# The last query piece behind the first scores, and the shared experts' gate and up products from float32r parts

## The chip, the cores and the metric

The kernel runs on one core of a Trainium2 chip. The time is that of one execution on the device in microseconds, taken as the median of several runs. Lower is better.

## The reference

Two layers work on 2048 tokens of 256 features and a context of 1601 rows:

```
x = x + cross_attention_16_heads(layernorm(x), ctx, mask)     # layer 0
x = x + mixture(layernorm(x))                                 # layer 0
x = x + sigmoid_attention(layernorm(x), ctx)                  # layer 1
x = x + ternary_feed_forward(layernorm(x))                    # layer 1

mixture: logits = t @ gate_w; two of 16 experts a token, 320 slots an expert;
         out = routed experts + mean over 2 shared experts of
               (silu(t @ sw1) * (t @ sw3)) @ sw2              # 256 -> 512 -> 256
```

Everything is float32.

## The kernel before

The kernel runs in stages, each with its own buffers; within a stage five engine programs run side by side and meet at semaphores. The order of the work of each engine is written out in the program.

**Attention of layer 0** (`project_and_attend`). The heads go in four groups of four, the queries in four blocks of 512: 16 steps. Scores are products of three-part rows (float32r high and low parts, with mask and maximum as extra rows) in `k_aug` and `q_aug`. A step has 13 key tiles; for each tile TensorE makes two pairs of score banks (`score`, L535), ScalarE exponentiates them (L714), and TensorE weighs the values into the bank `acc` (`weigh`, L549). Ahead of a step its row maxima have to be known: TensorE makes products into three ring banks (`max_chunk`, L503 and L510) and VectorE reduces each (L749 and L753). A step carries 52 such entries for the steps to come; the last 18 entries of a step's list (`LEAD`) belong to the step after next. The entries "rows" and "sums" in between turn the maxima and the sums of the probabilities.

Before step 0 the list of entries -1 runs while the projections are made: `FILLS` lists transposes of the normalised tokens ("turn"), projection pieces of 512 columns ("piece", L476: a float32 product in two parts, one for each chunk of 128 features), placements ("lay") and values. `LATE` spreads their parts over the entries. A piece is rounded to its float32r high part by ScalarE (L676), VectorE subtracts it for the low part (`split_piece`, L729), and SP stores both to DRAM. The last six pieces are queries; their parts are spread over the 18 entries of the lead. All fills use the four banks of `scores` in turn, and before the first score TensorE waits for all of them to be free (`wait_freed`):

```python
            for n in range(len(FILLS) - 3, len(FILLS) + 1):
                wait_freed(n)
            pe.wait_ge(max_placed, 32)
            for pair in range(2):
                score(0, 0, pair)
```

**Shared experts and routing** (`route_and_share`). Prologue: VectorE takes statistics and normalises four groups of four tiles (L884, L887, L899), TensorE transposes each group in two fills (L1051) into the four banks of `gu`, ScalarE copies them to `tokT` (L1136). The gate product (L1058) puts four token blocks side by side in columns. Then come the `EVENTS`: 32 units "up" (four token blocks, two shared experts of four feature tiles each), and a "down" for each block, which comes two units into the next block. A unit (L1078) makes the gate half and the up half, two chunks each, into one of two bank pairs of `gu`; ScalarE applies silu (L1146), VectorE multiplies into `hidden` (L1170), and unit n waits for the product of unit n-2. "down" (L1092) sums eight products a token tile, VectorE adds the result (L1175).

Routing runs beside it on VectorE, bound to events: `finish_gates` after unit 0, `best_gate` after units 1 and 2, `order_keys` and `lay_keys` after units 3 and 4, `take_keys` after unit 6 (L1228). Then 32 rounds of a binary search for each expert's capacity: VectorE counts (L1236), a small product sums over partitions (L1068), VectorE steps the candidate (L1246, L1247). There is a round after each half unit and eight in a "down". Round 16 begins with `lower_keys`; after round 32 come `rank`, `place` and `address`, then the sums of the next layer's weights (L1697) and its ternary weights, nine steps (`TERNARY_AT`). POOL scatters tokens to expert slots (L1037) once the addresses are there, into a DRAM region that SP has filled with zeros (L1022).

## Time and profile before

| | |
|---|---|
| median of 3 runs | 1362.98 us (1362.74 to 1363.07) |
| profiled execution | 1361.13 us |
| its span, first to last instruction | 1358.1 us |
| mean granted TensorE clock | 0.959 of 2.4 GHz |
| TensorE products, weight loads | busy 1245.3 us, 701.6 us |
| VectorE, ScalarE, POOL | busy 822.0 us, 692.8 us, 118.3 us |
| attention of layer 0, from its first scores | 95.5 to 646 us |
| shared experts and routing | 647.5 to 851.4 us |

Products are pipelined, so the busy time of one overlaps the next; starts that follow one another tell the pace. A float32 product shows as two records. The engine in brackets of a timeline line is the one that ended the idle time before it.

### The profile page before, as it was taken

The numbers are of one execution on the slowest core, as the hardware profiler recorded it, in microseconds if no ns is written. First come the engines' busy times: TensorE is split into PE (matmuls) and PEld (weight loads), VectorE is DVE, ScalarE is ACT, GpSimd is POOL, SyncE is SP. The second block draws the span as 40 slices with busy tenths as digits, with TensorE's granted clock in tenths as the row PEclk, the third lists the DMA queues.
The fourth block names the chain that finished last, engine by engine and source line by source line (L and its number), as shares of the span: only waits on it lengthen the run. The fifth ranks groups of instructions, "written<-read, shape, count | busy, mean of one in ns | idle before, by whom it ended". The sixth has DMA issues, their size and how long they took to land. (4 is left out here: it accounts for less than half of the span.)

```text
span 1358.1 us, 21365 instructions
## 1 busy us (share of the span) xinstructions
PE 1245.3 (92%) x8155; PEld 701.6 (52%) x8156; DVE 822.0 (61%) x1701; ACT 692.8 (51%) x949; POOL 118.3 (9%) x127
## 2 busy tenths in 40 slices
PE   6999999999999999999699999899999977999656
PEld 3544444444444444443355565576777755788425
DVE  4878999999999999980655542111111145322697
ACT  4337777777777777779311001122222214455495
POOL 3300000000000000000000072000000054000200
PEclk8898999999999999999799999899999997999878
DMA  6481000000000000000810021444444244000001
GB/s 204 79 218 29 13 10 11 11 11 13 13 14 13 13 14 13 2 2 2 329 53 1 0 90 35 160 156 158 163 144 167 91 71 65 1 0 1 20 0 62
DMA packets 55886, 83.35 MB, mean 61 GB/s; under 512 B 8829, under 2 KB 35453, under 8 KB 55294
## 3 DMA queue, kind: packets, MB, share of 16 engines
q1 hardware_dynamic: 51660, 73.05, 17.3%
q0 software_dynamic: 3072, 8.39, 3.1%
q8 instruction: 55, 0.90, 0.3%
q10 hardware_dynamic: 1074, 0.79, 0.2%
q14 instruction: 25, 0.20, 0.1%
HBM read 57.23 MB, written 24.25 MB: 60 GB/s over the span
## 5 line engine op out<-in xcount | busy, mean ns | idle before, releaser
L749 DVE TENSOR_REDUCE max_part<-ring 128x1 f32<-128x512 f32 x768 | 478.8, 684 | 39.9 <-PE ring L503 38.1
L714 ACT ACTIVATE probs<-scores 128x1024 f32<-128x1024 f32 (+1 forms) x416 | 421.2, 1026 | 103.7 <-PE scores L535 93.0
L535 PE MATMUL scores<-q_aug,k_aug 52*128 52x512 f32 (+1 forms) x832 | 290.6, 458 | 2.8 <-DVE parts L729 1.8
L503 PE MATMUL ring<-k_aug,q_aug 50*128 50x512 f32 x768 | 282.0, 456 | 3.7 <-DVE k_aug L743 1.9
L549 PE MATMUL acc<-probs,values 128*32 128x256 f32 (+1 forms) x3328 | 266.8, 393 | 2.4 <-ACT acc_sb L702 0.5
L503 PEld LDWEIGHTS ring<-k_aug,q_aug 50*128 50x128 f32 x768 | 119.6, 187 | 165.2 <-DVE max_part L749 126.5
L1552 DVE TENSOR_TENSOR ehidden<-esilu,egu 128x320 f32<-128x320 f32 x64 | 31.2, 487 | 205.6 <-ACT esilu L1515 205.6
L1456 PE MATMUL egu<-slot_rowsT,ew 128*128 128x320 f32 x512 | 143.3, 439 | 2.4 <-DMA ew<-in_ew 2.4
L549 PEld LDWEIGHTS acc<-probs,values 128*32 128x32 f32 (+1 forms) x3328 | 66.5, 108 | 132.8 <-issue 82.5
L535 PEld LDWEIGHTS scores<-q_aug,k_aug 52*128 52x128 f32 (+1 forms) x832 | 116.0, 182 | 21.5 <-ACT probs L714 13.2
L1078 PE MATMUL gu<-tokT,sw_sb 128*128 128x512 f32 x256 | 118.7, 609 | 4.4 <-DVE hidden L1170 4.3
L1456 PEld LDWEIGHTS egu<-slot_rowsT,ew 128*128 128x128 f32 x512 | 97.8, 192 | 44.5 <-issue 6.7
L1845 PE MATMUL o_bank<-v,z 128*128 128x256 f32 (+1 forms) x416 | 104.8, 379 | 0.0
L1146 ACT ACTIVATE silu<-gu 128x512 f32<-128x512 f32 x32 | 19.0, 597 | 145.0 <-PE gu L1078 141.4
L1515 ACT ACTIVATE esilu<-egu 128x320 f32<-128x320 f32 x64 | 28.0, 438 | 116.6 <-PE egu L1456 116.6
L1845 PEld LDWEIGHTS o_bank<-v,z 128*128 128x128 f32 (+1 forms) x416 | 72.4, 190 | 6.2
L1078 PEld LDWEIGHTS gu<-tokT,sw_sb 128*128 128x128 f32 x256 | 46.9, 193 | 55.5 <-issue 47.5
L1467 PE MATMUL ey_bank<-ew,ehidden 128*128 128x256 f32 x256 | 59.5, 385 | 3.7 <-DVE ehidden L1552 2.7
L434 POOL TENSOR_TENSOR x_tok<-x_tok,head_out 128x256 f32<-128x256 f32 x16 | 11.8, 735 | 572.7 <-DVE head_out L783 572.7
L1092 PE MATMUL y_bank<-sw_sb,hidden 128*128 128x256 f32 x256 | 58.5, 383 | 2.4 <-DVE hidden L1170 1.4
L1774 POOL DMA_INDIRECT got<-slots_out,fetch x32 | 34.0, 1062 | 280.9 <-SPq L1719 271.4
L1467 PEld LDWEIGHTS ey_bank<-ew,ehidden 128*128 128x128 f32 x256 | 47.3, 190 | 11.9 <-issue 4.4
(252 smaller groups left out, 1226.1 us busy)
## 6 DMA issues: line engine op xcount, KB each, us to landing
ew<-in_ew SPq DMA_DIRECT2D x48, 512.0 KB, 4.6
q_aug<-q_parts SPq DMA_DIRECT2D x90, 64.0 KB, 2.3
slots_in<-zeros SPq DMA_DIRECT2D x4, 1280.0 KB, 15.2
q_parts<-parts SPq DMA_DIRECT2D x8, 512.0 KB, 5.5
slot_rows<-slots_in SPq DMA_DIRECT2D x32, 128.0 KB, 4.1
slots_out<-y_sb SPq DMA_DIRECT2D x32, 128.0 KB, 1.8
k_aug<-k_parts SPq DMA_DIRECT2D x18, 200.1 KB, 6.9
k_parts<-parts SPq DMA_DIRECT2D x6, 512.0 KB, 5.3
```

The lines of the kernel that those rows point to most:

```text
L503: last = pe.matmul(b[:, :], q_aug[at:at + ROWS_MASKED, slot, pair, qt * P:(qt + 1) * P], k_aug[at:at + ROWS_MASKED, HG // 2 * g + pair, k ...
L535: last = pe.matmul(scores[pair][0:rows, par, :], k_aug[at:at + ROWS_ALL, HG // 2 * g + pair, t * P:t * P + rows], q_aug[at:at + ROWS_ALL, ...
L549: last = pe.matmul(acc[HEAD_PE * h:HEAD_PE * (h + 1), cols], values[0:rows, g, t, h, :], probs[slot][0:rows, h, cols], start=(t == 0 and h ...
L714: act.activation(probs[slot][0:rows, 2 * pair:2 * pair + 2, :], scores[pair][0:rows, :, :], ACT.Exp, scale=SCORE_SCALE).then_inc(score_fre ...
L749: dve.tensor_reduce(part[:, qt, 2 * pair + par, k:k + 1], b[:, :], AX.X, ALU.max).then_inc(ring_free, 1)
L1078: last = pe.matmul(gu[n % 2][:, j, :], w[:, s, c, f * P:(f + 1) * P], tokT[:, c, blk * BANK:(blk + 1) * BANK], start=(c == 0), stop=(c == ...
L1092: last = pe.matmul(y_bank[tt % 2][:, 0:D], hidden[blk % 2][:, u, tt * P:(tt + 1) * P], sw2[:, s, f, :], start=(u == 0), stop=(u == UB - 1))
L1456: last = pe.matmul(gu[f % 2][:, j, 0:CAP], w[i][:, c, f * P:(f + 1) * P], rowsT[i][:, c, :], start=(c == 0), stop=(c == DC - 1))
L1467: last = pe.matmul(y_bank[t][:, 0:D], hidden[i][:, f, t * P:(t + 1) * P], w2[i][:, f, :], start=(f == 0), stop=(f == FC - 1))
L1552: dve.tensor_tensor(hidden[i][:, f, :], silu[f % 2][:, :], gu[f % 2][:, 1, 0:CAP], ALU.mult).then_inc(h_done, 1)
L1774: pool.indirect_dma_start(out=got[k][:, t, :], out_offset=None, in_=slots_out_dram[:, :], in_offset=bass.IndirectOffsetOnAxis(ap=route["fe ...
L1845: last = pe.matmul(o_bank[tt][:, 0:D], z[i][0:rows, t, tt * P:(tt + 1) * P], v[0:rows, t, :], start=(t == 0), stop=(t == KT - 1))
```

## The change

The last piece of queries (`LAST_FILL`) leaves `LATE`. TensorE makes it after the first two pairs of scores, into the bank `acc`, which is not used before the first weighing; ScalarE rounds it after the first two exponentials, VectorE splits it after the entry with index 3 of step 0. Each pair of first scores waits for the fills of its own two banks. `projection_part`, `take_fill` and `split_piece` take their bank from `fill_bank`.

In the shared experts the transposed tokens are kept as float32r high and low parts: ScalarE's copy rounds, VectorE subtracts (`take_low`), and a bank is free after that. The weights sw1 and sw3 are loaded into the space of `hidden[1]`, rounded by ScalarE (`round_weights`) and subtracted by VectorE (shared expert 0) and POOL (shared expert 1). A half unit is high x high, high x low and low x high for both chunks; low x low is left out. The gate product takes both token parts as float32 products. The zeros are a tile of 128 columns that the DMA repeats.

```diff
-            spread(parts_of(range(BEFORE_LEAD, len(FILLS))), len(CHUNKS), LEAD // 2)
+            spread(parts_of(range(BEFORE_LEAD, len(FILLS) - 1)), len(CHUNKS), LEAD // 2)
...
+        LAST_FILL = len(FILLS) - 1
+        def fill_bank(n):
+            return acc if n == LAST_FILL else bank_of_scores[(n - LAST_FILL) % 4]
+        SPLIT_LAST_AT = 3
...
-                if part in (None, 0):
+                if part in (None, 0) and n < LAST_FILL:
                     wait_freed(n - 3)
...
                     if t == 0:
+                        if it == 0:
+                            wait_freed(LAST_FILL + 1)
                         pe.wait_ge(acc_free, it + 1)
...
-            for n in range(len(FILLS) - 3, len(FILLS) + 1):
-                wait_freed(n)
             pe.wait_ge(max_placed, 32)
             for pair in range(2):
+                for n in range(2 * pair, 2 * pair + 2):
+                    wait_freed(LAST_FILL - 3 + n)
                 score(0, 0, pair)
+            for part in range(DC):
+                projection_part(LAST_FILL, part)
...
+                    if it == t == 0:
+                        take_fill(LAST_FILL)
...
+                    if it == 0 and n == SPLIT_LAST_AT:
+                        split_piece(LAST_FILL)
...
-        tokT = m.sb("tokT", [P, DC, N])
-        sw1, sw3 = (m.sb(n, [P, SHARED, DC, F]) for n in ("sw1_sb", "sw3_sb"))
+        tok_hi, tok_lo = (m.sb(n, [P, DC, N], F32R) for n in ("tok_hi", "tok_lo"))
+        sw_lo = [m.sb(n, [P, SHARED, DC, F], F32R) for n in ("sw1_sb", "sw3_sb")]
+        sw_hi = [m.sb(n, [P, SHARED, DC, F], F32R) for n in ("sw1_hi", "sw3_hi")]
...
-        zeros = m.sb("zeros", [P, 2560])
+        zeros = m.sb("zeros", [P, D // 2])
...
+        def split_weight(engine, s, w):
+            low, high, raw = (x.rearrange("p c f -> p (c f)") for x in (sw_lo[w][:, s], sw_hi[w][:, s], sw_raw[w][s]))
+            engine.tensor_tensor(low, raw, high.bitcast(F32), ALU.subtract).then_inc(t_free, 1)
...
+            pool.wait_ge(t_free, SW_AT + 2)
+            for w in range(2):
+                pool.wait_ge(tok_rounded, SW_AT + 2 + w + 1)
+                split_weight(pool, 1, w)
             pool.wait_ge(zero_out, 16 * (SLOTS * D // (P * 2560)))
...
             for c in range(DC):
+                for part in (tok_hi, tok_lo):
+                    for j in range(BLOCKS):
+                        last = pe.matmul(small[GATE_PE * j:GATE_PE * (j + 1), :], gate_w[:, c, :],
+                                         part[:, c, j * BANK:(j + 1) * BANK].bitcast(F32),
...
-                for j, w in enumerate((sw1, sw3)):
-                    for c in range(DC):
+                for j in range(2):
+                    if blk == 0 and f == 0:
+                        pe.wait_ge(tok_rounded, SW_AT + 2 * s + j + 1)
+                        pe.wait_ge(t_free, SW_AT + 2 * s + j + 1)
+                    products = [(w[j], tok, c) for c in range(DC) for w, tok in ((sw_hi, tok_hi), (sw_hi, tok_lo), (sw_lo, tok_hi))]
+                    for i, (w, tok, c) in enumerate(products):
                         last = pe.matmul(gu[n % 2][:, j, :], w[:, s, c, f * P:(f + 1) * P],
-                                         tokT[:, c, blk * BANK:(blk + 1) * BANK], start=(c == 0), stop=(c == DC - 1))
+                                         tok[:, c, blk * BANK:(blk + 1) * BANK], start=(i == 0), stop=(i == len(products) - 1))
...
+            round_weights(0)
             act.wait_ge(gated, 1)
             act.activation(logitsT[:, :], small[:, :], ACT.Copy).then_inc(gated_copied, 1)
+            round_weights(1)
...
+            def take_low(g):
+                for f in range(DC * g, DC * (g + 1)):
+                    dve.wait_ge(tok_rounded, f + 1)
+                    cols = slice(g * BANK, (g + 1) * BANK)
+                    dve.tensor_tensor(tok_lo[:, f % DC, cols], gu[f % 4 // 2][:, f % 2, :], tok_hi[:, f % DC, cols].bitcast(F32),
+                                      ALU.subtract).then_inc(t_free, 1)
+
+            norm.on_vector(dve, x_tok, before=lambda g: take_low(0) if g == NORM_GROUPS - 1 else None)
+            for g in range(1, NORM_GROUPS):
+                take_low(g)
+            for w in range(2):
+                dve.wait_ge(tok_rounded, SW_AT + w + 1)
+                split_weight(dve, 0, w)
```

## Rows read from the trace of the kernel before

**Rows 1.** Windows, start of the attention body: us, busy time by engine, PEclk, DMA share, GB/s
```profile
95.60:109.20 13.60, 12.85 (x66) 6.03 (x66) 7.08 (x12) 7.87 (x8) 0.00 (x0) 0.50 0.80 131
109.20:122.00 12.80, 12.80 (x128) 5.35 (x124) 12.22 (x21) 9.89 (x11) 0.00 (x0) 1.00 0.00 1
```

**Rows 2.** Timeline, end of the lead: start us, us, engine, line, out<-in, [idle before]
```profile
93.16 0.50 PE L503 MATMUL ring<-k_aug,q_aug 50*128 50x512 f32 x1
...
94.37 0.74 DVE L729 SCALAR_TENSOR_TENSOR parts<-scores,bq_col,parts 128x512 fp32r<-128x512 f32 x1
...
95.47 1.15 PE L535 MATMUL scores<-q_aug,k_aug 52*128 52x512 f32 x4 [1.81 <-DVE parts L729]
...
98.63 3.68 DVE L749 TENSOR_REDUCE max_part<-ring 128x1 f32<-128x512 f32 x6 [3.52 <-PE ring L503]
```

**Rows 3.** Windows of the shared-expert stage, from its first unit to its end
```profile
664.74:692.50 27.76, 25.87 (x69) 11.33 (x66) 16.12 (x38) 7.35 (x11) 0.00 (x0) 1.00 0.72 271
692.50:756.80 64.30, 62.82 (x236) 39.10 (x235) 36.87 (x153) 6.88 (x12) 0.00 (x0) 1.00 0.00 1
756.80:787.10 30.30, 26.81 (x88) 16.12 (x87) 19.25 (x46) 1.79 (x3) 4.08 (x4) 0.94 0.04 13
787.10:851.40 64.30, 62.48 (x211) 39.34 (x209) 18.23 (x27) 6.57 (x11) 31.36 (x28) 1.00 0.17 60
```

**Rows 4.** Timeline, TensorE, units of the last token block
```profile
814.74 20.76 PE L1078 MATMUL gu<-tokT,sw_sb 128*128 128x512 f32 x48
```

**Rows 5.** Timeline, search rounds: TensorE and VectorE
```profile
727.10 0.38 PE L1068 MATMUL small<-cnt,const 128*128 128x1 f32 x2 [1.48 <-DVE r L1236]
...
738.01 0.68 DVE L1170 TENSOR_TENSOR hidden<-silu,gu 128x512 f32<-128x512 f32 x1
...
738.84 0.28 PE L1068 MATMUL small<-cnt,const 128*128 128x1 f32 x2
...
739.16 0.16 DVE L1246 TENSOR_SCALAR inc<-small 128x1 f32<-128x1 f32 x1 [0.47 <-PE small L1068]
...
739.95 0.08 DVE L1236 DVE_READ_ACCUMULATOR r<-lo,cand 128x1 f32 x1
```

**Rows 6.** Timeline around the second weight sum
```profile
781.79 5.31 PE L1078 MATMUL gu<-tokT,sw_sb 128*128 128x512 f32 x8 [2.51 <-DVE hidden L1170]
...
784.53 2.28 DVE L1697 TENSOR_REDUCE w_abs<-ff_w 128x1 f32<-128x2048 f32 x1
```

**Rows 7.** Timeline, TensorE: float32r products in a row, two places of the kernel
```profile
21.01 0.63 PE L487 MATMUL scores<-parts,sel_k 128*128 128x512 f32 x2
...
35.54 0.73 PE L487 MATMUL scores<-parts,sel_k 128*128 128x512 f32 x2
...
36.20 0.50 PE L503 MATMUL ring<-k_aug,q_aug 50*128 50x512 f32 x1
...
1128.79 0.28 PE L1835 MATMUL l_bank<-q_rest,kT 128*128 128x256 f32 x1
...
1129.49 0.27 PE L1835 MATMUL l_bank<-q_rest,kT 128*128 128x256 f32 x1
```

**Rows 8.** Timeline, end of the stage's prologue
```profile
658.60 1.38 DVE L899 TENSOR_SCALAR ln_normed<-x_tok,ln_meanvar,ln_rstd 128x256 f32<-128x256 f32 x4
...
662.24 0.60 ACT L1136 ACTIVATE tokT<-gu 128x512 f32<-128x512 f32 x1 [0.26 <-PE gu L1051]
...
662.89 1.92 PE L1058 MATMUL small<-tokT,gate_w_sb 128*32 128x512 f32 x16 [0.69 <-ACT tokT L1136]
```

**Rows 9.** Page, costliest groups: ScalarE's exponentials, POOL's additions
```profile
L714 ACT ACTIVATE probs<-scores 128x1024 f32<-128x1024 f32 (+1 forms) x416 | 421.2, 1026 | 103.7 <-PE scores L535 93.0
...
L434 POOL TENSOR_TENSOR x_tok<-x_tok,head_out 128x256 f32<-128x256 f32 x16 | 11.8, 735 | 572.7 <-DVE head_out L783 572.7
```

**Rows 10.** Timeline, units 3 to 6 and the product of unit 3
```profile
677.81 14.36 PE L1078 MATMUL gu<-tokT,sw_sb 128*128 128x512 f32 x32 [0.55 <-DVE hidden L1170]
...
683.82 0.69 DVE L1170 TENSOR_TENSOR hidden<-silu,gu 128x512 f32<-128x512 f32 x1
```

More of the change, by code:

```diff
@@ L136, in project_and_attend @@
         acc = m.ps("acc", [P, BANK])
-        bank = [scores[i // 2][:, i % 2, :] for i in range(4)]
+        bank_of_scores = [scores[i // 2][:, i % 2, :] for i in range(4)]
         x_in = [m.sem(f"x_in{g}") for g in range(NORM_GROUPS)]
@@ L454, in projection_part @@
             def projection_part(n, part=None):
-                b = bank[n % 4]
+                b = fill_bank(n)
                 kind = FILLS[n][0]
-                if part in (None, 0):
+                if part in (None, 0) and n < LAST_FILL:
                     wait_freed(n - 3)
@@ L668, in take_fill @@
                     _, g, c = FILLS[n]
-                    act.activation(normedT[:, c, g * BANK:(g + 1) * BANK], bank[n % 4], ACT.Copy).then_inc(copied, 1)
+                    act.activation(normedT[:, c, g * BANK:(g + 1) * BANK], fill_bank(n), ACT.Copy).then_inc(copied, 1)
                 elif kind == "piece":
@@ L675, in take_fill @@
                         act.wait_ge(parts_out[j % SLOTS_PARTS], 16 * (j // SLOTS_PARTS))
-                    act.activation(parts[j % SLOTS_PARTS][:, 0, 0:n1 - n0], bank[n % 4][:, 0:n1 - n0], ACT.Identity,
+                    act.activation(parts[j % SLOTS_PARTS][:, 0, 0:n1 - n0], fill_bank(n)[:, 0:n1 - n0], ACT.Identity,
                                    bias=(bq if which == "q" else bk)[:, mm:mm + 1]).then_inc(hi_done, 1)
@@ L685, in take_fill @@
                     act.activation(values[0:rows, :, t, :, 0:W],
-                                   bank[n % 4][0:rows, 0:D].rearrange("p (g h w) -> p g h w", g=GROUPS, h=HG), ACT.Copy
+                                   fill_bank(n)[0:rows, 0:D].rearrange("p (g h w) -> p g h w", g=GROUPS, h=HG), ACT.Copy
                                    ).then_inc(copied, 1)
             act.wait_ge(wk_in, 32)
-            for n in range(len(FILLS)):
+            for n in range(LAST_FILL):
                 if FILLS[n] == ("piece", FIRST_Q):
@@ L728, in split_piece @@
                 dve.wait_ge(hi_done, nth_piece(j))
-                dve.scalar_tensor_tensor(lo, bank[n % 4][:, 0:n1 - n0], (bq if which == "q" else bk)[:, mm:mm + 1],
+                dve.scalar_tensor_tensor(lo, fill_bank(n)[:, 0:n1 - n0], (bq if which == "q" else bk)[:, mm:mm + 1],
                                          hi.bitcast(F32), ALU.add, ALU.subtract).then_inc(split_done, 1)
@@ L933, in route_and_share @@
         const = m.sb("const", [P, C_ALL])
-        zeros = m.sb("zeros", [P, 2560])
+        zeros = m.sb("zeros", [P, D // 2])
         silu = [m.sb(f"silu{i}", [P, BANK]) for i in range(2)]
         hidden = [m.sb(f"hidden{i}", [P, SHARED * FC, BANK]) for i in range(2)]
+        sw_raw = [[hidden[1][:, DC * (2 * s + w):DC * (2 * s + w + 1), :] for s in range(SHARED)] for w in range(2)]
         gu = [m.ps(f"gu{i}", [P, 2, BANK]) for i in range(2)]
@@ L1013, in _ @@
             for s in range(SHARED):
-                sp.dma_start(sw1[:, s], a["sw1"][s].rearrange("(c p) f -> p c f", p=P)).then_inc(sh_in, 16)
-                sp.dma_start(sw3[:, s], a["sw3"][s].rearrange("(c p) f -> p c f", p=P)).then_inc(sh_in, 16)
+                for w, name in zip(sw_raw, ("sw1", "sw3")):
+                    sp.dma_start(w[s], a[name][s].rearrange("(c p) f -> p c f", p=P)).then_inc(sh_in, 16)
+            for s in range(SHARED):
                 sp.dma_start(sw2[:, s], a["sw2"][s].rearrange("(c p) f -> p c f", p=P)).then_inc(sh_in, 16)
@@ L1056, in _ @@
             for c in range(DC):
-                for j in range(BLOCKS):
-                    last = pe.matmul(small[GATE_PE * j:GATE_PE * (j + 1), :], gate_w[:, c, :], tokT[:, c, j * BANK:(j + 1) * BANK],
-                                     start=(c == 0), stop=(c == DC - 1), tile_position=(0, GATE_PE * j))
+                for part in (tok_hi, tok_lo):
+                    for j in range(BLOCKS):
+                        last = pe.matmul(small[GATE_PE * j:GATE_PE * (j + 1), :], gate_w[:, c, :],
+                                         part[:, c, j * BANK:(j + 1) * BANK].bitcast(F32),
+                                         start=(c == 0 and part is tok_hi), stop=(c == DC - 1 and part is tok_lo),
+                                         tile_position=(0, GATE_PE * j))
             last.then_inc(gated, 1)
-            pe.wait_ge(sh_in, 16 * 3 * SHARED)
             pe.wait_ge(const_in, 16)
@@ L1305, in address @@
                     dve.wait_ge(idx_ready, k + 1)
-            norm.on_vector(dve, x_tok)
+            def take_low(g):
[7 more added lines that the diff above has]
+                take_low(g)
+            for w in range(2):
+                dve.wait_ge(tok_rounded, SW_AT + w + 1)
+                split_weight(dve, 0, w)
             dve.wait_ge(gate_in, 32)
```

18 lines of the change are left out of this document (13 added, 5 removed).

## The prediction

> **What bounds the kernel now.** I read the windows of the two places that the change touches, then their timelines.
>
> In the attention body the reader should compare two neighbouring stretches [rows 1]: from 95.6 to 109.2 us TensorE ran at granted clock 0.50 (1.2 GHz) and VectorE was busy 7.08 of 13.60 us; from 109.2 on, at 1.00 (2.4 GHz), VectorE is busy 12.22 of 12.80. So VectorE's max reductions pace the body, except just after its start, where a slow TensorE starves them. The lines of that start [rows 2] show why it is slow: TensorE issued the last ring product of the lead at 93.16, idled until VectorE had split the last query piece (94.37 + 0.74), issued the first scores at 95.47, and VectorE had nothing to reduce until 98.63. The clock fell in those pauses.
>
> The shared-expert stage is TensorE's [rows 3]: busy 25.87 of 27.76, 62.82 of 64.30, 26.81 of 30.30 and 62.48 of 64.30 us. But two stretches inside it are VectorE's: the gate arithmetic up to about 690 us, and the routing arithmetic between 757 and 787.
>
> **Part 1, the last query piece.** Its two parts leave TensorE's queue in the lead: four records of 0.43 us [rows 4] and the change-over, 1.8 us. VectorE loses one split of 0.74 there [rows 2]; with less to wait for it becomes the lead's bound, and I let its last split end 1.6 us earlier, near 93.5. The first scores of pair 0 now need older banks alone, those of pair 1 the split of the last piece but one; the moved projection is queued behind them on TensorE, and all of step 0 behind it. So: pair 1 near 93.6 to 94.1, the projection 1.7 us to 95.8, the next scores and ring products to 96.4, the first reduction near 96.85 instead of 98.63: 1.8 us gained. The first exponential comes earlier too, but nothing waits for ScalarE there, and the moved copy on it (0.7 us) is covered likewise. VectorE gets the split back in step 0, after four reductions: 0.65 us. TensorE's first weighted sum now waits for it, about 1 us, while two ring banks are full, so VectorE does not starve. On SP the key loads for group 3 are queued behind the store of the moved piece and go some 5 us later; they are needed two steps on.
>
> The larger term is the clock. TensorE's pause of 1.8 us, a burst of scores, and a second pause become one of about 1.6 us with dense products behind it. A pause of 1.48 [rows 5] left the clock at 1.00 [rows 3]; one of 2.51 is followed by eight records in 5.31 us [rows 6], where 0.43 each would be 3.6. I take it that the clock stays up. Then VectorE, busy 7.08 of the 10.6 us from 98.63 to 109.2, runs at the next window's 95%: 3.0 us, and 0.3 for the remainder of the slow spell. Sum: -1.8 + 0.65 - 3.3 = -4.4 us. If the clock falls all the same, the projection takes 3.4 us instead of 1.7, the first reduction comes near 99.5, and the split is added: +1.5.
>
> **Part 2, one product.** A float32 product is two records; 48 of them take 20.76 us, so 0.429 each [rows 4], and a half unit (gate or up, two chunks) is four: 1.716. It becomes six float32r products with weights of their own. The trace has no long run of these at 512 columns. The nearest rows [rows 7]: in the second attention seven float32r products of 256 columns, each with a 128x128 load, start between 1128.79 and 1129.49, 0.117 apart, which is 0.01 over a quarter of a record. At 512 columns half a record is 0.2145, the lower bound. The upper one is 0.33: two products of 512 columns from 35.54 to 36.20, the load of the second not yet there. A pair behind other products took 0.63 where that pair took 0.73, so 0.10 less on one load: 0.23. I take 0.22, since the stream of seven is the only one in which loads run ahead throughout. Six are 1.32 and save 0.39 a half unit, 0.78 a unit; at 0.2145 they save 0.43; at 0.33 they cost 0.27 more.
>
> The Trainium skill ("TensorE: Matmul & The Clock Gate", The mechanism) says that a weight load overlaps running products only where the two use different row groups. These loads fill all 128 rows, so by that rule each product would carry its load, and the half unit would grow as it does at 0.33. The seven starts 0.117 apart disagree with the rule.
>
> **Part 2, the prologue.** VectorE gets eight subtractions of 128x512, near 0.65 each (0.68 for the product of this shape [rows 5]). Two stand ahead of the last statistics, so the last normalisation ends near 661.3, not at 659.98 [rows 8]. The last bank is then freed by the fourth subtraction, 662.6; transposes 0.86, copy 0.60, last subtraction 0.65 and their signals: the gate product starts near 665.1 instead of 662.89, 2.2 late. It has twice the products, 16 records more in four columns side by side: 4 x 0.43 = 1.7. Together 3.9 late; with the clock at its lower level there up to 3.4 more. The rounding and subtracting of the weights hides. ScalarE's four copies of 128x1024 are near 1.03 each, VectorE's two subtractions at most 1.4 each, done near 668 while the gate product runs to 668.6; POOL's two, at four times 0.735 [rows 9], end near 677, and unit 4, the first to need them, comes after 679. Uncovered, each would cost up to 3 us. ScalarE's wait for the weights' loads stands ahead of the gate's copy, at 664.2; TensorE used them from 664.74 on. The zero fill in pieces of 512 bytes may take several times as long, and the next layer's loads are queued behind it on SP; their first use is by the weight sum ahead of the one at 784.53 [rows 6], and DMA moves 1 GB/s in the 64 us before [rows 3].
>
> **Part 2, where the saving counts**, in the stage's order.
> Units 0 to 6: the logits wait for the gate and unit 0, so they come 3.9 - 0.8 = 3.1 late, and from there VectorE works almost without pause to the gating product of unit 3 at 683.82 [rows 10]. Unit 5 waits for that product (683.82 + 0.69 + 3.1 = 687.6 where it began near 684.7, two units after 677.81), then units 5 and 6 are 1.6 shorter: the search starts 1.1 to 1.3 us late; +1.1 is taken.
> The search has 31 intervals between counting rounds: ten lie in down products, one is VectorE's (lower_keys, to 727.10 [rows 5]), 20 are half units that save 0.39 if VectorE follows. It takes up a round 0.32 us after the small product (738.84, 739.16), ends it 1.19 after (740.03), and every other time a gating product of 0.68 follows: free again at 1.87 at the most, with the next round due at 1.32 + 0.23 for the small product + 0.32 = 1.87. It just follows: -7.8.
> Units 18 to 21: the first two save 1.6. Then VectorE's addresses and the weight sum that ends at 784.53 + 2.28 [rows 6] hold units 21 and 22, and the faster products of 20 and 21 wait: -1.6.
> Units 22 to 31, 20 half units beside light VectorE work: -7.8.
> Sum: 1.1 - 7.8 - 1.6 - 7.8 = -16.1 us. Of 64 half units 44 count.
>
> **Rivals.**
> A, the clock falls at the body's start all the same: part 1 gives +1.5 instead of -4.4. For it: it fell there after a pause hardly longer. Against it: one pause, dense products behind. Total -14.6: 1348.4.
> B, VectorE's rounds become the bound of the search. For it: no margin above. Against it: the gating product overlaps its neighbours by some 0.08 in the trace. If the ten intervals with a gating product stretch by 0.3, 3 us are lost: 1345.5.
> C, slower: the loads are not hidden, 0.33 a product. 44 half units at +0.27 are +11.9, the prologue and a longer unit 0 +4.4, less part 1's 4.4: +11.9, 1375. It decides above 0.29 a product. For it: the pair at 0.33. Against it: the seven at 0.117.
> D, no change: 0.29 a product, 44 x 0.02 + 3.5 - 4.4 = 0. No row has such a pitch in a stream.
>
> **How the numbers follow.** The profiled execution took 1361.13 us (span 1358.1 and 3.0 around it), 1.85 below the median of 1362.98; the difference is carried to the median. -4.4 - 16.1 = -20.5: 1342.5. Chances: forecast 0.56, A 0.25, B 0.11, C 0.06, D 0.02. At 0.2145 a product 44 half units give 1.8 more, 1340.7, and the gate's recovery some more: the low end is 1339. The high end takes in A and B, and on top of A a gate product at the lower clock: 1348.4 + 3.4, 1352. About 0.2% (2.7 us) is what a measurement can tell from no change: faster 0.92, same 0.02, slower 0.06.
>
> **What would show it.** Right: products of the units 0.22 apart, the gate product near 3.6 us, keys turned about 1 us later counted from the stage's start, the stage's end 16 us earlier so counted; the first reduction of the body 1.8 us earlier, and clock 1.00 in the 13 us behind it. Wrong: float32r starts 0.25 apart or more, clock 0.50 after the first scores, or counting products that wait for VectorE in the search.

## The result, and the profile after

The changed kernel takes 1355.33 us against 1362.98 (medians of eleven runs each), a ratio of 0.9941 with a 95% interval of 0.9924 to 0.9958: 6 to 10 us faster. Executions over 1.5% above the fastest of the same kernel are left out of the ratios, not of the medians. The forecast was 1342.5 with a range from 1339 to 1352. The sign is right; the time lies 3.3 us above the range, and less than half of the forecast 20.5 us came. The profiled execution took 1353.76 us, span 1352.0, 6.1 less than before.

Five milestones cut the span: the body's end (ScalarE's last copy of the sums starts, 644.3 before and 642.1 after), the routing keys turned on TensorE, the first weight sum of the next layer, the last product of the shared experts, the first expert's first product. Stage lengths in us, before, after, forecast difference:

| | before | after | difference | forecast |
|---|---|---|---|---|
| to the body's end | 644.3 | 642.1 | -2.2 | -4.4 |
| prologue and units 0 to 6, to the keys | 47.7 | 52.5 | +4.8 | +1.1 |
| search, units 18 to 20, to the weight sum | 94.9 | 86.9 | -8.0 | -9.4 |
| to the last shared product | 63.7 | 58.3 | -5.4 | -7.8 |
| to the first expert product | 8.8 | 8.5 | -0.3 | 0 |
| from there to the end | 498.7 | 503.7 | +5.0 | 0 |

The windows of the body's start, after (us, busy time by engine in the order PE, PEld, DVE, ACT, POOL with the number of instructions, PEclk, DMA share, GB/s), beside [rows 1]:

```profile
98.90:109.40 10.50, 10.50 (x66) 4.18 (x66) 6.08 (x11) 4.59 (x5) 0.00 (x0) 0.51 1.02 167
109.40:122.00 12.60, 12.60 (x127) 5.53 (x119) 11.78 (x22) 9.61 (x10) 0.00 (x0) 1.00 0.02 3
```

The granted clock falls to its lower level all the same, 3 us later than before and for 3 us less, and VectorE starves again: busy 6.08 of 10.50 us. The timeline of that start, beside [rows 2]:

```profile
91.85 0.50 PE L543 MATMUL scores<-q_aug,k_aug 52*128 52x512 f32 x2 [0.96 <-DVE parts L743]
92.29 1.98 PE L484 MATMUL acc<-probs,wq 128*128 128x512 f32 x4
...
94.97 2.48 DVE L763 TENSOR_REDUCE max_part<-ring 128x1 f32<-128x512 f32 x4 [3.21 <-PE ring L511]
...
97.37 0.74 DVE L743 SCALAR_TENSOR_TENSOR parts<-acc,bq_col,parts 128x512 fp32r<-128x512 f32 x1
...
98.21 0.64 PE L559 MATMUL acc<-probs,values 128*32 128x256 f32 x8 [0.81 <-ACT probs L726]
```

The moved projection (L484) runs behind the first scores at full clock, as forecast, and the first reduction comes 3.7 us earlier, not 1.8. But of the 3.7 only 2.2 reach the body's end.

The windows of the shared-expert stage, after: units 0 to 6, from there to unit 18 (the search and what follows it), units 18 to 21, the rest. [rows 3] is divided elsewhere: its second window ends with the last round of the search, at 756.8, and unit 18 began at 768.5. So its first and last lines compare directly, the two between them only in their sum:

```profile
667.99:694.65 26.66, 22.29 (x93) 16.81 (x89) 18.00 (x38) 8.95 (x12) 4.74 (x2) 0.94 0.72 228
694.65:764.52 69.87, 66.83 (x334) 56.82 (x332) 41.75 (x167) 7.18 (x12) 0.00 (x0) 1.00 0.00 1
764.52:781.74 17.22, 11.95 (x54) 9.25 (x54) 14.73 (x34) 2.39 (x4) 4.11 (x4) 1.00 0.07 24
781.74:840.20 58.46, 56.99 (x250) 47.80 (x249) 17.76 (x27) 5.98 (x10) 31.23 (x28) 0.97 0.19 66
```

TensorE's share in the first line fell from 93% to 84%: the first units now wait. The timeline of the gate, unit 0 and VectorE's first steps shows for what, beside [rows 8] and [rows 4]. First VectorE's subtract of the logits' maximum as it was before:

```profile
669.93 0.42 DVE L1183 TENSOR_TENSOR work<-logits,col 128x256 f32<-128x256 f32 x1
```

and now the timeline after:

```profile
663.11 1.94 PE L1088 MATMUL small<-tok_hi,gate_w_sb 128*32 128x512 f32 x8 [1.41 <-DVE tok_lo L1358]
...
667.99 0.50 PE L1113 MATMUL gu<-tok_hi,sw_hi 128*128 128x512 f32 x1
...
668.33 0.39 PE L1113 MATMUL gu<-tok_lo,sw_hi 128*128 128x512 f32 x1
...
668.56 0.40 PE L1113 MATMUL gu<-tok_hi,sw_sb 128*128 128x512 f32 x1
...
669.83 4.74 POOL L1029 TENSOR_TENSOR sw_sb<-hidden,sw_hi 128x1024 fp32r<-128x1024 f32 x2 [24.07 <-ACT sw_hi L1177]
...
671.58 0.42 DVE L1227 COPY logits<-small 128x256 f32<-128x256 f32 x1 [5.92 <-PE small L1141]
...
672.04 0.42 DVE L1229 TENSOR_REDUCE col<-logits 128x16 f32<-128x256 f32 x1
...
672.49 2.36 DVE L1230 TENSOR_TENSOR work<-logits,col 128x256 f32<-128x256 f32 x1
...
678.05 0.50 PE L1113 MATMUL gu<-tok_hi,sw_hi 128*128 128x512 f32 x1 [3.86 <-DVE hidden L1217]
```

Three things stand here. The gate took 4.88 us (663.11 to 667.99), not 3.4 to 3.6: its first eight products took 1.94. Products of a unit start 0.23 apart (0.2275 on average over a unit), not 0.22. And VectorE's subtract took 2.36 us where the same step took 0.42 before; it ends 0.28 us behind GpSimd's second split (669.83 + 4.74 = 674.57), and VectorE's steps behind it come as much later, among them the product that unit 2 waits for. Two rounds of the search, beside [rows 5]:

```profile
698.58 0.28 PE L1099 MATMUL small<-cnt,const 128*128 128x1 f32 x2
...
700.19 0.28 PE L1099 MATMUL small<-cnt,const 128*128 128x1 f32 x2
...
700.51 0.16 DVE L1293 TENSOR_SCALAR inc<-small 128x1 f32<-128x1 f32 x1
```

A half unit is 1.61 us there, 1.94 before: 0.33 saved for a forecast 0.39, six products at 0.0075 more each making 0.045 of the difference. Around the weight sum, beside [rows 6]:

```profile
776.43 0.50 PE L1113 MATMUL gu<-tok_hi,sw_hi 128*128 128x512 f32 x1 [3.22 <-DVE hidden L1217]
...
781.50 0.38 PE L1747 MATMUL small<-w_abs,ones_sq 128*128 128x2 f32 x2 [2.05 <-DVE w_abs L1756]
781.74 0.67 PE L1113 MATMUL gu<-tok_hi,sw_hi 128*128 128x512 f32 x1
782.21 0.63 PE L1113 MATMUL gu<-tok_lo,sw_hi 128*128 128x512 f32 x1
...
785.20 0.43 PE L1113 MATMUL gu<-tok_hi,sw_sb 128*128 128x512 f32 x1
785.47 0.40 PE L1113 MATMUL gu<-tok_hi,sw_hi 128*128 128x512 f32 x1
```

From 781.74 eight products start 0.43 apart, at half clock, behind waits of 3.22 us (unit 21) and 2.05 us (the sum): 1.6 us lost. Last, windows from the combination's first fetch to the first steps of the second attention, before:

```profile
1098.20:1111.90 13.70, 13.70 (x57) 10.03 (x56) 7.63 (x15) 3.55 (x5) 10.45 (x11) 1.00 0.57 86
...
1119.70:1139.70 20.00, 11.28 (x40) 8.00 (x41) 11.90 (x35) 7.91 (x18) 15.73 (x15) 0.59 0.71 93
1139.70:1180.00 40.30, 38.35 (x202) 31.88 (x201) 13.09 (x44) 19.83 (x42) 1.67 (x2) 1.00 0.05 10
```

and after:

```profile
1087.70:1102.80 15.10, 15.10 (x51) 9.95 (x50) 7.41 (x14) 3.55 (x5) 11.45 (x13) 0.84 0.54 93
...
1110.70:1130.60 19.90, 12.02 (x40) 8.35 (x41) 11.50 (x34) 7.54 (x17) 15.85 (x14) 0.51 0.58 95
1130.60:1172.40 41.80, 39.84 (x202) 33.09 (x201) 13.57 (x45) 19.99 (x43) 0.00 (x0) 0.96 0.02 4
```

Between the same steps it takes 1.4 us more in the first line and 1.5 in the third, with a lower clock. The change doesn't touch them. Over 80 us that hold these stretches the clock was

```profile
1090.00:1170.00 80.00, 60.85 (x284) 46.45 (x283) 37.87 (x110) 29.20 (x60) 33.98 (x32) 0.89 0.40 58
```

before and

```profile
1080.00:1160.00 80.00, 62.82 (x266) 46.40 (x265) 37.13 (x109) 27.76 (x58) 33.40 (x32) 0.81 0.33 58
```

after: some 17 us at half clock before, some 31 after.

### The profile page after: what moved, and what is told of

The parts are those of the page before. It is cut to its first block and busy times, and to the rows that moved or that the text cites. A ratio compares the mean times of both kernels' runs of the same rounds, so it can differ in the third digit from the quotient of the medians.

```text
span 1352.0 us, 21675 instructions
## 1 busy us (share of the span) xinstructions
PE 1236.7 (91%) x8300; PEld 729.0 (54%) x8300; DVE 831.8 (62%) x1711; ACT 695.9 (51%) x953; POOL 120.3 (9%) x129
## 5 line engine op out<-in xcount | busy, mean ns | idle before, releaser
L1113 PE MATMUL gu<-tok_hi,sw_hi 128*128 128x512 f32 x128 | 54.5, 426 | 7.6 <-DVE hidden L1217 7.6
L1127 PEld LDWEIGHTS y_bank<-sw_sb,hidden 128*128 128x128 f32 x256 | 47.6, 190 | 9.2 <-DVE hidden L1217 1.8
```

The costliest lines, as they stand in the source:

```text
L1113: last = pe.matmul(gu[n % 2][:, j, :], w[:, s, c, f * P:(f + 1) * P], tok[:, c, blk * BANK:(blk + 1) * BANK], start=(i == 0), stop=(i == l ...
L1127: last = pe.matmul(y_bank[tt % 2][:, 0:D], hidden[blk % 2][:, u, tt * P:(tt + 1) * P], sw2[:, s, f, :], start=(u == 0), stop=(u == UB - 1))
```

## The experiments

Fourteen kernels ran, in four groups on one chip each (e1 to e4, e5 to e8, e9 to e12, e13 and e14), each timed against the kernel before on that chip, which took 1361.52, 1362.31, 1363.13 and 1364.79 us in the four. The table has each kernel's median, its ratio to the kernel before with the interval (it is not the ratio of the two medians), and from its one profile the body's end and the stage lengths of the table above.

| kernel | median | ratio, interval | body's end | to keys | to weight sum | to last shared | to expert | to end |
|---|---|---|---|---|---|---|---|---|
| before | 1362.98 | | 644.3 | 47.7 | 94.9 | 63.7 | 8.8 | 498.7 |
| after | 1355.33 | 0.9941, 0.9924-0.9958 | 642.1 | 52.5 | 86.9 | 58.3 | 8.5 | 503.7 |
| e1 piece alone | 1364.43 | 1.0022, 1.0005-1.0039 | 643.1 | 49.7 | 94.9 | 63.7 | 8.4 | 498.6 |
| e2 products alone | 1356.37 | 0.9961, 0.9945-0.9977 | 646.5 | 53.1 | 88.5 | 56.7 | 8.4 | 503.4 |
| e3 split on VectorE | 1352.84 | 0.9934, 0.9913-0.9955 | 646.8 | 51.4 | 86.8 | 56.7 | 8.2 | 500.6 |
| e4 hot prologue | 1351.58 | 0.9933, 0.9906-0.9960 | 643.7 | 50.8 | 88.3 | 56.7 | 8.2 | 501.3 |
| e5 before, held | 1358.26 | 0.9968, 0.9952-0.9984 | 645.9 | 46.7 | 95.0 | 63.7 | 9.8 | 495.2 |
| e6 piece, held | 1359.41 | 0.9961, 0.9932-0.9991 | 646.4 | 46.7 | 94.9 | 63.7 | 9.4 | 495.9 |
| e7 products, held | 1350.19 | 0.9916, 0.9881-0.9950 | 647.5 | 50.7 | 86.9 | 58.2 | 11.2 | 493.6 |
| e8 after, held | 1351.35 | 0.9896, 0.9844-0.9949 | 646.9 | 50.8 | 86.8 | 58.3 | 11.6 | 496.1 |
| e9 split first | 1354.31 | 0.9929, 0.9901-0.9957 | 638.9 | 51.1 | 88.4 | 56.7 | 8.6 | 503.0 |
| e10 gate, one part | 1351.86 | 0.9908, 0.9891-0.9924 | 645.4 | 49.5 | 86.8 | 56.7 | 8.9 | 502.7 |
| e11 two products | 1339.11 | 0.9807, 0.9783-0.9830 | 651.2 | 50.4 | 82.7 | 51.0 | 8.0 | 502.7 |
| e12 mended | 1344.45 | 0.9837, 0.9810-0.9864 | 644.9 | 48.8 | 86.9 | 56.7 | 7.9 | 496.6 |
| e13 mended, split first | 1344.52 | 0.9858, 0.9832-0.9884 | 639.5 | 48.9 | 86.8 | 56.7 | 7.9 | 494.9 |
| e14 mended products | 1344.28 | 0.9843, 0.9820-0.9865 | 645.5 | 48.9 | 88.4 | 56.7 | 8.2 | 497.0 |

**e1 and e2, the two parts alone.** e1 is the kernel before with the hunks of `project_and_attend` of the change, e2 with those of `route_and_share`.

> The last query piece alone is moved; the shared experts stay in float32. Theory, from the changed kernel's trace: the body ends 2.2 us earlier (its last copy of the sums ended at 642.1 for 644.3), because TensorE's clock still falls to 0.50 for some 10 us a little later than before, and nothing after it is moved, so the time falls by about 2.2 us. Rival, the forecast: the clock stays at 1.00 and the time falls by 4.4 us. A third theory: what the body gains is lost again in the stages behind it, as 5 us were lost behind the shared experts in the changed kernel, and the time stays within 0.5 us.

> The float32r products alone; the last query piece stays where it was before. Theory: the shared experts' stage gives 8.9 us as in the changed kernel (from 13.2 to 8.9 are read there: the experts' first product comes 11.1 us earlier, of which 2.2 are the body's), and if the 5 us lost behind it are a matter of where the clock's falls lie in one execution, the median falls by 6 to 9 us. Rival, the forecast: 16.1 us. If the loss of 5 us belongs to the change, the median falls by 4 us or less.

The piece alone came out 2.9 us slower, which no theory had; its profile shows a body 1.2 us shorter and a prologue 2.0 us longer, with the gate begun at half clock. That execution took 1361.01, 3.4 us under the median, so where the 2.9 us went isn't shown. The products alone gave 5.1 us, between the theory's 6 and the 4 of the third reading. Their profile repeats the loss at the end: 503.4 us behind the first expert product for 498.7 and 498.6 in the two kernels with float32. Its search is 1.6 us longer than the changed kernel's, for a fall of the clock that the pair above doesn't have, behind the round that `lower_keys` opens:

```profile
732.40 0.38 PE L1083 MATMUL small<-cnt,const 128*128 128x1 f32 x2 [1.81 <-DVE r L1267]
...
732.80:736.20 3.40, 3.40 (x10) 2.72 (x11) 1.34 (x8) 0.60 (x1) 0.00 (x0) 0.50 0.00 0
```

(the second line is a window). TensorE waits 1.81 us there in the changed kernel too, for 1.48 before [rows 5]; of the eleven profiles with three products the clock fell in four (e2, e4, e9, e14), which are those with 88.3 to 88.5 us to the weight sum.

**e3, GpSimd's split.** The changed kernel with these lines:

```diff
-            pool.wait_ge(t_free, SW_AT + 2)
-            for w in range(2):
-                pool.wait_ge(tok_rounded, SW_AT + 2 + w + 1)
-                split_weight(pool, 1, w)
...
             round_weights(0)
+            round_weights(1)
             act.wait_ge(gated, 1)
...
-            round_weights(1)
...
-            for w in range(2):
-                dve.wait_ge(tok_rounded, SW_AT + w + 1)
-                split_weight(dve, 0, w)
+            for s in range(SHARED):
+                for w in range(2):
+                    dve.wait_ge(tok_rounded, SW_AT + 2 * s + w + 1)
+                    split_weight(dve, s, w)
```

> The changed kernel, with the second shared expert's weights rounded before the gate's logits are awaited and split on VectorE in its idle time before the logits, so that GpSimd splits nothing. Theory: VectorE's subtract of the logits' maximum took 2.36 us for 0.42 because GpSimd's split ran beside it; without it the subtract takes 0.42 us again, every step of VectorE's chain behind it comes 1.9 us earlier, the keys are turned 1.5 to 2 us earlier, and the time falls by some 1.5 to 2 us against the changed kernel (about 10 us under the kernel before). Rival: the subtract waited for something else, or the units are bound by TensorE anyway, and the time is that of the changed kernel (about 8 us under the kernel before).

Its timeline:

```profile
677.51 0.42 DVE L1225 TENSOR_REDUCE col<-logits 128x16 f32<-128x256 f32 x1
677.96 0.42 DVE L1226 TENSOR_TENSOR work<-logits,col 128x256 f32<-128x256 f32 x1
```

The subtract is back at 0.42 us, and from the logits' copy to the keys it is 21.1 us for 23.1 in the changed kernel: 1.9, as the theory has it. Counted from the body's end the keys come only 1.1 us earlier, since the clock came back later still in this profile and the gate took 5.65 us for 4.88. The median lies 8.7 us under the kernel before, within the scatter of either reading; the profile decides. The Trainium skill states the rule that was missed ("SBUF — State Buffer", SBUF: two separate sides): VectorE and GpSimd share a pair of ports that one holds for a whole instruction, and a VectorE operation with two operands in SBUF needs it while GpSimd reads there. The rows agree: the copy (from a PSUM bank) and the reduce, with one operand, took their 0.42 beside GpSimd's split, the subtract, with two, ended behind it.

**e4, the clock ahead of the gate.** The changed kernel with transposes in TensorE's waits, whose result nothing reads (24, 6, 12 and 2 ahead of the four groups, 8 ahead of the gate):

```diff
+            def keep_clock(n):
+                for _ in range(n):
+                    pe.transpose(wide[:, 0:P], ident[:, :], ident[:, :])
```

> The changed kernel, with transposes of the identity into an unused bank put into TensorE's waits from the body's end to the gate's product. Theory: the granted clock stays at or comes back to 1.00 before the gate's product, which then takes 3.4 to 3.7 us for 4.9, the logits come 1.3 us earlier, and as VectorE's chain behind them sets the units 0 to 6, the time falls by 1.3 us or a little more. Rival: the clock falls all the same, the added transposes lengthen TensorE's queue, the gate begins up to 1 us later and the time is 0 to 1 us longer than the changed kernel's.

```profile
664.22 1.07 PE L1095 MATMUL small<-tok_hi,gate_w_sb 128*32 128x512 f32 x8 [0.80 <-DVE tok_lo L1365]
665.11 1.04 PE L1095 MATMUL small<-tok_lo,gate_w_sb 128*32 128x512 f32 x8
...
667.79 0.50 PE L1120 MATMUL gu<-tok_hi,sw_hi 128*128 128x512 f32 x1
```

The gate takes 3.57 us (664.22 to 667.79), the forecast's size, for 4.88, and the keys come 1.7 us earlier counted from the body's end. The theory holds in the profile; executions from 1343.9 to 1361.7 us can't show a gain of this size in the median.

**e5 to e8, the clock held in three places.** The kernel before, e1, e2 and the changed kernel, each with such transposes ahead of the gate, between the shared experts and the first expert, behind the last expert and around the first queries of the second attention.

> The kernel before, with transposes of the identity into unused banks put into TensorE's waits from the body's end to the gate, between the shared experts and the first expert, and from the last expert to the attention over the retrieved tokens, so that the clock does not fall in them. Theory: half-clock stretches of some 2.2 us cost at the first expert's products and 1 to 2 us around the first queries go, and the time falls by 2 to 5 us. Rival: the waits are set by transfers and VectorE, and it stays within 1 us.

> The last query piece moved as in the change, shared experts in float32, and the same transposes in the waits. Theory: the piece alone came out 3 us slower because the clock's fall ahead of the gate lasted 20.5 us for 13.7 and cost 2 us there; with the clock held there it keeps what the body gains, and the time is 1 to 2.5 us under that of the kernel before with the same transposes. Rival: the loss lies in the body itself, and it is 1 to 3 us over it.

> The float32r products without the move of the query piece, with the same transposes in the waits. Theory: the 2.3 to 4.4 us that the four kernels with these products lose behind the shared experts (259 us from the combination's first row to the end for 255.7) are falls of the clock in waits, and go with them; the gate's product takes 3.6 us for 4.9. Against the kernel before with the same transposes the time falls by 9 to 11 us (5 without the transposes). Rival: the loss behind the stage is of another kind and stays, and the difference is 4 to 7 us.

> The changed kernel whole, with the same transposes in the waits. Theory: the two parts add, 1 to 2.5 us from the piece and 9 to 11 from the products, so that it stands 10 to 13 us under the kernel before with the same transposes and 13 to 17 us under the kernel before itself. Rival: it stands 8 us under the kernel before, as the changed kernel does, because what the clock gives back in one place is taken by transfers or VectorE in the next.

The kernel before gains 4 us from the transposes alone, the products 8.1 us over it (1350.19 for 1358.26, with a body 1.6 us longer in the profiles), under the theory's 9 to 11. The loss behind the stage is no longer seen (493.6 and 496.1 us for 495.2 and 495.9). No gain of the piece is seen: +1.2 us in both pairs of medians, and by the ratios -1 and -3 us, all within the intervals. So e8 stands 6.9 us under e5 and 11.0 under the kernel before, between its theory and its rival. One place went wrong, in the timeline of e8:

```profile
842.99 1.69 PE L1073 MATMUL wide<-ident 128*128 128x128 f32 x14
...
845.07 1.34 SPq L1465 DMA_DIRECT2D slot_rows<-slots_in  x3
```

The transposes behind the last shared product made TensorE the last to finish the stage, and the next stage's loads, which wait for all engines, left about 1 us later; with these and twelve more ahead of the first expert it is 11.6 us for 8.5 from the last shared product to that expert. e12 leaves these out.

**e9, the split of the piece.** The changed kernel with one number, so that VectorE splits the piece behind the first of its reductions and not behind the fourth:

```diff
-        SPLIT_LAST_AT = 3
+        SPLIT_LAST_AT = 0
```

> The changed kernel, with VectorE splitting the last query piece behind the first of its reductions, not behind the fourth, so that the first sums can be taken some 1 to 1.5 us earlier. Theory: the clock's fall at the body's start, seen in all six kernels with the moved piece that have run, goes with TensorE's short products and waits there and not with this one wait; the clock still falls for 10 us or more, and the body ends within 1 us of the changed kernel's, the time within 1.5 us. Rival: the first weighting's wait on the split is what lets the clock fall; it then stays at 1.00 and the body ends 2 to 4 us earlier.

Windows of its body's start:

```profile
96.00:98.00 2.00, 1.23 (x8) 0.44 (x4) 1.69 (x3) 2.00 (x3) 0.00 (x0) 1.00 0.00 0
98.00:100.00 2.00, 1.69 (x13) 0.74 (x13) 2.00 (x5) 1.03 (x2) 0.00 (x0) 1.00 0.74 243
100.00:102.00 2.00, 2.00 (x22) 1.25 (x22) 1.44 (x5) 1.19 (x2) 0.00 (x0) 1.00 1.11 205
```

The theory fell in this profile: the clock stays at 1.00 throughout, VectorE is busy 1.4 to 2.0 of each 2 us, and the body ends at 638.9 us, 3 to 8 us before the other kernels with the moved piece up to then. Yet the median is within 1.1 us of the changed kernel's, and the six executions go from 1347.0 to 1361.3 us.

**e10 and e11, what a product is worth.** e10 leaves `tok_lo` out of the gate, e11 leaves the products of `tok_lo` out of gate and up:

```diff
-                for part in (tok_hi, tok_lo):
+                for part in (tok_hi,):
...
-                    products = [(w[j], tok, c) for c in range(DC) for w, tok in ((sw_hi, tok_hi), (sw_hi, tok_lo), (sw_lo, tok_hi))]
+                    products = [(w[j], tok, c) for c in range(DC) for w, tok in ((sw_hi, tok_hi), (sw_lo, tok_hi))]
```

> The changed kernel with the gate's product from the upper part of the tokens alone (the lower part is left out of the gate). Theory: with the gate's start where it is, half the products save 1.5 to 1.9 us, as part of them still run at half clock; VectorE's chain behind the logits sets the units up to the keys, so the keys come as much earlier and the time falls by 1.5 to 1.9 us against the changed kernel. Rival: the units 0 to 6 are bound by their products, and less than 0.5 us is left.

> The changed kernel with two products for three in gate and up (the product of the tokens' lower part is left out). Theory: each left-out product is worth its pitch of 0.2275 us wherever TensorE is the bound: 0.455 us in each of the 20 half units of the search (9.1 us), 0.91 us in each of the ten units behind it (9.1 us), nothing in the units 18 to 21, whose waits on VectorE grow, and 0 to 2 us before the search: 18 to 20 us under the changed kernel. Rival: VectorE's chain of a search round is nearly as long as the half unit of 1.605 us, and the search gives 3 us or less: 12 to 14 us under the changed kernel.

e10 brought the keys 3.0 us earlier than the changed kernel, counted from the body's end, more than the theory: half the gate is 1.7 us at full clock (from its start to the logits 5.45 us for e4's 7.17), and here the clock was back when the gate began. Its median lies 3.5 us under the changed kernel's. e11, by the medians, stands 16 us under the changed kernel, by the ratios 18. The timeline of its search:

```profile
705.19 0.38 PE L1099 MATMUL small<-cnt,const 128*128 128x1 f32 x2
...
705.61 0.16 DVE L1293 TENSOR_SCALAR inc<-small 128x1 f32<-128x1 f32 x1 [0.47 <-PE small L1099]
...
706.54 0.38 PE L1099 MATMUL small<-cnt,const 128*128 128x1 f32 x2
```

A half unit is 1.35 to 1.38 us there, and 0.24 saved, not 0.455: with two products VectorE's round is the bound, and the small product waits for it (0.37 to 0.40 us a round). With three, at 1.61, TensorE is. So the rival theory is right about the search and the size between the two comes from the other stages: from the weight sum to the last shared product it is 51.0 us for 56.7 to 58.3, though this profile has a half-clock stretch there.

**e12 to e14, the losses mended.** e12 is e3 with transposes ahead of the gate, of units 2, 21 and 22, behind the last expert and around the first queries; e13 is e12 with the split first; e14 is e12 without the moved piece.

> The changed kernel, with the second expert's split on VectorE ahead of the logits (GpSimd splits nothing), and transposes of the identity in TensorE's waits ahead of the gate, of units 2, 21 and 22, behind the last expert and around the first queries; none between the shared experts and the first expert, where they made the block end 1 us later. Theory: the subtract's 1.9 us, the gate's 1.3, half-clock stretches of some 1.7 us at units 2 and 22 and 2 to 3 us around the queries add up, and the time stands 6 to 9 us under the changed kernel, 14 to 17 us under the kernel before. Rival: what one place gains the next loses, and it stands no more than 3 us under the split on VectorE alone (8.7 us under the kernel before).

> The mended kernel with the last piece split behind the first reduction. Theory: with that order the clock can stay at 1.00 through the body's start, as in the profile with the split first alone, whose body ended at 638.9 us for a mean of 644.8 in the other kernels with the moved piece; where it stays the body ends 5 to 6 us earlier, and if the order is what decides, the median falls by 4 to 6 us against the mended kernel (1338 to 1340 us where that took 1344). Rival: whether the clock stays is a matter of the single execution, with either order; the times spread over some 8 us and the median is within 2 us of the mended kernel's.

> The mended kernel without the moved query piece. Theory: the piece as the change moves it is worth what it does to the body's end, on average 1.2 us (644.8 for 646.1 us), so this kernel takes 0 to 2 us more than the mended one, and its times spread less, as those of the kernels without the moved piece did (4 to 5 us for 10 to 18). Rival, the forecast: with the waits elsewhere filled the piece is worth its 4.4 us, and this kernel takes 3 to 6 us more.

e12 stands 18.7 us under the kernel before, 1.4 to 1.9% by its interval, more than the theory's 14 to 17, and its windows over the stretch shown above have the clock at its upper level:

```profile
1085.00:1097.60 12.60, 12.60 (x51) 9.11 (x50) 7.49 (x14) 3.55 (x5) 9.55 (x11) 1.00 0.52 90
...
1105.40:1124.20 18.80, 17.14 (x120) 14.88 (x121) 11.34 (x34) 8.36 (x19) 15.14 (x13) 1.00 0.54 88
1124.20:1165.80 41.60, 38.52 (x201) 31.46 (x199) 14.96 (x52) 20.24 (x43) 3.12 (x4) 1.00 0.08 16
```

In e13's profile the body's start again ran at 1.00 and the body ended at 639.5, that execution took 1336.73 us; the others in the ratio took 1344.3 to 1350.1, so the median is e12's. e14, without the piece, has the same median, and by the ratios it stands 1 us above e12 and 2 under e13. The rival to e13 holds. Of e14's two readings the forecast's 4.4 us isn't seen; intervals of some 3 us to either side leave the theory's 0 to 2 open.

## Why the prediction was wrong

In the profiled pair 14.4 us of the forecast 20.5 are missing (span -6.1): 2.2 in the body, 3.7 up to the keys, 1.4 in the search and the units to the weight sum, 2.4 to the last shared product, 5.0 in the stages behind, less 0.3 ahead of the first expert. By the prediction's own steps:

**The stages behind, counted at nothing: 5.0 us.** The sum ended with the shared experts; what follows was taken to keep its length. In all seven profiles of kernels with these products and no transposes behind the stage (the changed one, e2 to e4, e9 to e11) it is 500.6 to 503.7 us, in the two with float32 498.6 and 498.7. With transposes in the waits the difference is gone (e5 to e8). Over the 80 us around the combination and the second attention's start the granted clock is 0.81 to 0.83 in the seven, 0.89 in the two, and 0.96 to 1.00 in the seven with transposes there (e5 to e8, e12 to e14). So the loss is falls of the clock behind waits of TensorE, as far as filling the waits shows it. What decides that they lie worse in a kernel whose experts begin 10 us earlier was not found.

**"The rounding and subtracting of the weights hides": 1.9 us.** As work it hid, and unit 4 never waited for it. But GpSimd's two splits held VectorE's subtract, and the logits' chain is the one that sets the units up to the keys. Shown by e3. The prediction costed the split as time on GpSimd and as lateness of its result, not as a hold on another engine.

**"With the clock at its lower level there up to 3.4 more": 1.3 of the 1.5 us by which unit 0 came later than the forecast's 3.9.** It was a side case and it happened. The gate's start was right, 2.4 late for a forecast 2.2 (counted from the body's end), and its doubling too (1.7 us at full clock by e10 against e4, 1.7 forecast). The granted clock was back at 1.00 from 665.8 on, 2.7 us into the gate; in the kernel before from 662.2 on, 0.7 us ahead of it. That the half clock cost the 1.3 us is shown by e4. Why it came back late isn't known. TensorE now waits 1.41 us for VectorE's last subtract where it waited 0.69 [rows 8], but that doesn't decide it: e1, with the waits of the kernel before, ran its gate at half clock too (3.57 us for 1.85), and e9, with the wait of 1.41, ran it at full clock (3.57 us for 4.88):

```profile
661.72 3.64 PE L1074 MATMUL small<-tokT,gate_w_sb 128*32 128x512 f32 x16 [0.69 <-ACT tokT L1152]
...
659.73 1.07 PE L1088 MATMUL small<-tok_hi,gate_w_sb 128*32 128x512 f32 x8 [1.41 <-DVE tok_lo L1358]
```

(e1, then e9). So the full clock that the forecast found at the gate of the kernel before was that execution's. Half clock at unit 2, behind a wait of 3.86 us, cost nothing up to the keys: from the logits' copy to them it is 21.1 us in e3 with it and in e12 without. GpSimd's 1.9 us, the gate's 1.3 and 0.2 of its start make 3.4 of the 3.7 us by which the keys are later than the forecast has them.

**"I take it that the clock stays up": 2.2 us in this pair, some 4 on the average of the profiles.** It fell in nine of nine profiles with the split where the change puts it, and stayed in two of two with the split first. The body's end over the nine is 645.6 us on the mean (642.1 to 651.2), over the five profiles with the piece in its old place 645.9 (644.3 to 647.5): of the 4.4 us 0.3 are left, and like the pair's 2.2 (642.1 is the earliest of the nine, 644.3 of the five) they lie within the scatter. With it failed "so VectorE does not starve": with the split behind the fourth reduction the first weighted sum came at 98.21, and from 98.9 on VectorE was busy 6.08 of 10.50 us at half clock. Rival A was right about the clock and wrong about the price: the first reduction came at 94.97, not 99.5. Where the clock stays the body ends some 6 us earlier, so the size of the gain was about right, for executions of that kind. But since e9 and e13 have the medians of their partners and executions 8 us and more apart, I read it so that the clock stays in some executions and not in others; only the profiled ones show it.

**"I take 0.22": 1.8 us of what is missing in the search and behind it.** The pitch is 0.2275, the row of 0.23 [rows 7], not the stream's quarter record. 40 half units of six products at 0.0075 make 1.8 us. Rival C's unhidden loads are out: every load fills 128 rows, and each still hides but for 0.013 us over half a record. For these products that disagrees with the Trainium skill's rule on row groups ("TensorE: Matmul & The Clock Gate", The mechanism).

**Units 22 to 31: another 1.6 us** from the half clock behind unit 21's wait; 56.7 us in the profiles where it falls ahead of the units, 58.3 where it falls on them. The prediction had a pause with such a price before the change [rows 6] and didn't ask whether a longer one, which it forecast, would cost it again in shorter products.

Right were: the search is TensorE's (rival B is out at three products, in at two, by e11: its margin is 0.24 us a half unit, where the prediction had none), units 18 to 21 give 1.4 of a forecast 1.6, zero fill and late key loads cost nothing (in the trace no engine waits for either), and the chain of terms from unit to unit. The first reduction came 3.7 us earlier where 1.8 was forecast; that surplus didn't reach the body's end. Two sums of the prediction are slightly off: VectorE's 7.08 of 10.6 us at 95% give 3.1 us, not 3.0, and 0.2145 for 0.22 in 44 half units gives 1.5 us, not 1.8.

## What to carry to other kernels

A faster product makes TensorE wait more often, and behind a wait its next work may run at half clock: cost each new wait with what stands behind it, in untouched stages too, and see whether unused TensorE time can be filled (here 4 us in the kernel before; the mended kernel e12 stands 18.7 us under the kernel before on its chip, e3 without the transposes 8.7 on its own). An operation moved to GpSimd is not free because GpSimd idles: look which VectorE steps with two operands in SBUF run beside it. A gain at a point where the clock falls in some executions can't be read from one profile; a spread of executions wider than that of the kernel before is the sign.

## What the runs showed of the hardware

- One and the same body, that of the change, ended between 642.1 and 651.2 us in nine profiles, with granted clock 0.50 near its start for 10 to 24 us; with one VectorE operation of 0.74 us moved by three places it ran at 1.00 throughout in two of two.
- A 128x256 subtract of two SBUF operands on VectorE took 2.36 us for 0.42 beside a 128x1024 subtract on GpSimd; a reduce and a copy at its side took their usual 0.42.
- Float32r products of 512 columns with a 128x128 load each start 0.2275 us apart at granted clock 1.00, which is 0.013 over half a record of a float32 product (0.429), and 0.43 apart at 0.50.
- Transposes whose result nothing reads lengthened no stage where TensorE waits inside it (e4, e12), and made the next stage's loads leave 1 us later where they were the last work of one (e8).
